# PE's three page hints in the first turn of a Gram-triangle kernel: order and places changed

## The diff under test

The three hints are placed differently, and the three never-taken branches with them. Before, each hint was marked inside a test for the first set, and its branch stood two or three lots further on, in the order second, third, fourth part. After, the hint at the third part is PE's first instruction, ahead of the wait for the identity matrix; the hint at the fourth part comes after the wait for the first lot, ahead of that lot's flips; the hint at the second part comes inside a test for the first set, ahead of the fifth lot (`range(4, 5)`). The branches stand after the third, the fifth and the last lot of a set. Of the three tests for the first set one is left.

```diff
--- before.py
+++ after.py
@@ -256,12 +256,6 @@
             (never,) = nc.alloc_registers("never", engines=[pe.engine])
             pe.reg_mov(never, 0)
 
-            def hint_in_first(s):
-                with pe.If(s == 0):
-                    pe.reg_mov(never, 0)
-                    at = pe.mark_branch_hint_location()
-                return at
-
             def never_to(part, hint):
                 here = f"short_of_{part}"
                 pe.br_ne(never, 0, on_true=part, on_false=here).branch_hint(hint)
@@ -272,21 +266,26 @@
                 nc.switch_bb(name, parent=turn)
 
             SECOND_PART, THIRD_PART, FOURTH_PART = LOT * 3 // 4, LOT // 4, LOT * 3 // 4
+            to_third = pe.mark_branch_hint_location()
             pe.wait_ge(ident_ready, 1)
+            lot_ready(0, 0)
+            pe.reg_mov(never, 0)
+            to_fourth = pe.mark_branch_hint_location()
             flip_lots(0, range(0, 1))
             with pe.Fori(0, SETS) as s:
                 turn = nc.cur_bb
-                hint = hint_in_first(s)
                 flip_lots(s, range(1, 3))
-                never_to("second_part", hint)
-                hint = hint_in_first(s)
-                flip_lots(s, range(3, 6))
-                never_to("third_part", hint)
-                hint = hint_in_first(s)
-                flip_lots(s, range(6, LOTS - 1))
+                never_to("third_part", to_third)
+                flip_lots(s, range(3, 4))
+                with pe.If(s == 0):
+                    pe.reg_mov(never, 0)
+                    to_second = pe.mark_branch_hint_location()
+                flip_lots(s, range(4, 5))
+                never_to("fourth_part", to_fourth)
+                flip_lots(s, range(5, LOTS - 1))
                 first_half_ready(s)
                 flip_lots(s, range(LOTS - 1, LOTS))
-                never_to("fourth_part", hint)
+                never_to("second_part", to_second)
                 products(0, range(0, SECOND_PART))
                 part_begins("second_part", turn)
                 products(0, range(SECOND_PART, LOT))
```

## What the kernel has to compute

```python
# r_dense_features: (2048, 64, 128) float32
_IU, _JU = np.triu_indices(64, k=1)
gram = jnp.einsum('bfd,bgd->bfg', dense_features, dense_features)
return gram[:, _IU, _JU]          # (2048, 2016)
```

## Where the time went without the edit

| | before |
|---|---|
| median of 3 runs | 231.99 us (231.2 to 232.23) |
| profiled execution, its time | 232.47 us |
| profiled execution, its span | 230.7 us |
| mean granted clock of TensorE | 0.981 |
| PE busy | 210.6 us (91%) |
| DVE busy | 174.4 us (76%) |
| ACT busy | 122.6 us (53%) |
| DMA, mean over the span | 363 GB/s |
| instruction packets, queue q8 | 4 packets, 0.07 MB |
| chain that ended last | PE 87%, DMA 5%, issue 2%, DVE 2%, SPq 1% |

### Profiler output for the unedited kernel

How to read it: one execution, slowest core, us unless ns; L and a number is a source line. 1 busy time by engine, 2 the same in 40 slices (tenths; PEclk the granted TensorE clock), 3 DMA queues, 4 the chain that set the end, 5 groups by cost and what they waited for, 6 DMA issues and landing times.

```text
span 230.7 us, 20908 instructions
## 1 busy us (share of the span) xinstructions
PE 210.6 (91%) x9224; PEld 205.4 (89%) x9224; DVE 174.4 (76%) x674; ACT 122.6 (53%) x242; POOL 67.5 (29%) x485
## 2 busy tenths in 40 slices
PE   2865699999999999999999999999999999999950
PEld 2745699999999999999999999999999999999940
DVE  0212298897969798897969797988979697988973
ACT  3550193746648292846557391937556482928440
POOL 1000015070704224070705133160706042250730
PEclk9997999999999999999999999999999999999995
DMA  6999159999999999999999999999999999997044
GB/s 223 395 415 395 38 200 399 372 407 410 402 421 380 418 417 411 406 408 416 409 417 397 402 388 412 415 410 410 399 413 405 418 412 405 411 412 311 13 169 179
DMA packets 21180, 83.83 MB, mean 363 GB/s; under 512 B 2352, under 2 KB 2608, under 8 KB 21168
## 3 DMA queue, kind: packets, MB, share of 16 engines
q1 hardware_dynamic: 21168, 83.70, 91.4%
HBM read 67.17 MB, written 16.52 MB: 363 GB/s over the span
## 4 chain that ended last, share of the span: by engine, by line
PE 87%; DMA 5%; issue 2%; DVE 2%; SPq 1%; DVEq 0%
PE flip_ps L203 47%; PE wide_ps L221 26%; PE narrow_ps L227 14%; DMA x_rows<-x_dram 5%; DVE triangles L362 2%; SPq L151 1%; DVE columns L350 0%; DVE corner L373 0%; DVEq L44 0%; DVE triangles L386 0%; DVE corner L371 0%
## 5 line engine op out<-in xcount | busy, mean ns | idle before, releaser
L203 PE MATMUL flip_ps<-ident,x_rows 128*128 128x128 f32 x1032 | 119.0, 276 | 7.3 <-DMA x_rows<-x_dram 6.9
L203 PEld LDWEIGHTS flip_ps<-ident,x_rows 128*128 128x128 f32 x1032 | 113.6, 141 | 9.3 <-issue 7.4
L140 POOL COPY triangles<-corner 128x7 f32<-128x7 f32 (+30 forms) x479 | 66.8, 198 | 156.8 <-DVE corner L373 156.8
L308 ACT ACTIVATE x_flipped<-flip_ps 128x512 f32<-128x512 f32 x192 | 101.4, 598 | 16.1 <-PE flip_ps L203 16.1
L227 PE MATMUL narrow_ps<-x_flipped 128*32 128x31 f32 x4096 | 91.7, 194 | 4.2 <-issue 4.2
L227 PEld LDWEIGHTS narrow_ps<-x_flipped 128*32 128x32 f32 x4096 | 90.5, 111 | 4.5 <-issue 4.5
L221 PE MATMUL wide_ps<-x_flipped 128*32 128x63 f32 x4096 | 92.7, 222 | 0.0
L221 PEld LDWEIGHTS wide_ps<-x_flipped 128*32 128x32 f32 x4096 | 86.8, 113 | 2.7 <-issue 2.7
L362 DVE STREAM_TRANSPOSE triangles<-columns 128x64 f32<-128x64 f32 x496 | 73.8, 209 | 2.2
L350 DVE COPY columns<-wide_ps 128x504 f32<-128x504 f32 x64 | 43.7, 683 | 31.4 <-PE wide_ps L221 29.9
L317 ACT ACTIVATE columns<-narrow_ps 128x496 f32<-128x496 f32 x32 | 18.7, 586 | 84.3 <-PE narrow_ps L227 84.3
(11 more groups left out here) (3 smaller groups left out, 0.3 us busy)
## 6 DMA issues: line engine op xcount, KB each, us to landing
x_rows<-x_dram SPq DMA_DIRECT2D x128, 512.0 KB, 7.3
out_dram<-triangles SPq DMA_DIRECT2D x15, 1008.0 KB, 8.1
out_dram<-triangles SPq DMA_DIRECT2D x1, 444.0 KB, 2.5
out_dram<-triangles SPq DMA_DIRECT2D x1, 316.0 KB, 3.0
out_dram<-triangles SPq DMA_DIRECT2D x1, 248.0 KB, 2.7
x_rows<-x_dram SPq DMA_DIRECT2D x1, 64.0 KB, 5.1
```

The source lines that it names most:

```text
L140: m = pool.tensor_copy(*packed(parity, c))
L203: t = pe.transpose(flip_ps[:, at:at + P], x_rows[:, n // BANKS, j, :], ident[:, :])
L308: act.activation(*flips_of(n), ACT.Copy).then_inc(flip_by_act, 1)
```

## Timing with the edit

Change in run time: +0.67%.

The changed kernel takes 233.28 us (median of 11 runs, 232.49 to 235.16) against 231.62 us for the kernel before in the same rounds: ratio 1.0067, 95% interval 1.0045 to 1.0088. The change made the kernel 1.7 us slower.

What follows compares the result with a forecast made beforehand. PE was taken to bound the kernel, never waiting from 28.58 us on. Removing stops and adding a clock cost gave 231.99 - 4.2 + 0.3 = 228.1 us; the forecast was 228.2 us, range 227.2 to 231.9.

Steps and rivals of the forecast that it cites:

- What bounds the kernel, and where the stops come from: Whole kernel: PE bounds it, 87% of the chain; its first-turn stops of 2.44 and 1.78 us are late program pages.
- Only one of three hints was in time before: First turn before the change: page four's hint worked (packet at 13.00); the other two fetched nothing in time.
- All three land before 20 us, 4.2 us saved: First turn: earlier, wider-spaced hints bring all three pages before 20 us, so stops of 2.44 + 1.78 us leave the chain.
- If page five's hint is lost, 2.1 us saved: First turn: page five's hint, given with the first lot, may be lost again; then only about 2.1 us saved, 229.9 us.
- The way to slower: First turn: overlapping hints replace one another, page four is lost, a third stop of 1.9 us gives 233.9; slower had 0.12.
- the clock only as something that comes back inside a stop: First stop: PE enters at half clock, which returns inside the stop; running on without it costs about 0.3 us.

## Afterwards

### Why the prediction was wrong

**The main cause.** In these traces PE's program comes in pages of about 16 KB, each eight packs of products long; pages three, four and five are entered at about packs 9, 17 and 25, and hold the branch targets `second_part`, `third_part` and `fourth_part`. Where a page was late PE stopped (3.67, 3.02 and 1.01 us in the kernel without hints). The new order makes the first turn's one timely hint name page five of PE's program instead of page four. The hint at page four, as PE's first instruction (0.82 us), brings nothing with the hint at page five behind it (4.32 us, with the first lot). Page four then comes on demand (its packet starts at 22.50, after page three was entered at 20.76 us), in a costlier place than page five did (8.37 against 6.64 us from page three to the flips of the second turn, see below). With the targets of these two hints exchanged and nothing else touched, the kernel took 231.9 us, 0.9967 of the 232.3 us of the kernel before in the same rounds (0.9938 to 0.9997), against 1.0067 (1.0045 to 1.0088) for the change: 1.0%, or 2.3 us by the two ratios (1.4 us between the two medians, which are from different rounds), for which of two pages is asked for. With the hint at page five removed the ratio was 0.9973 (0.9949 to 0.9998).

**What bounds the kernel, and where the stops come from: right.** The prediction said that PE is never idle after the first turn, and that its two stops there, named only "issue" in the profile (2.44 and 1.78 us), are late pages of program. With all hints removed there were three such stops, 3.67, 3.02 and 1.01 us, eight packs apart, and over all the traces PE went on 2.3 to 2.9 us after the start of an instruction packet. From the second turn on nothing differed: 202.1 us from there to the end both before and after. Each of the four packets of the first turn carries 0.02 MB on a queue of its own (q8).

**"Only one of three hints was in time before": right, but the wrong lesson was drawn.** The prediction read from the instruction packets (13.00 for page four, 19.75 and 24.50 on demand) that two hints had failed, and laid it to their being late and close together. Earlier places were to cure this. That a hint can bring its page ahead of its time the runs show: with page three hinted alone, at 9.74 us, its packet started at 14.75 us and PE did not stop at its entry; without hints it started at 18.25 us and the stop was 3.67 us.

**"All three land before 20 us, 4.2 us saved": the step that failed.** Giving a hint earlier did not by itself bring its page earlier: the hint at page four stood at 8.53 us before (packet at 13.00) and at 0.82 us in the change (packet on demand, 22.50). A page four hint as PE's first instruction had its packet at 8.25 us when no second hint followed. When a hint 3.5 us behind it followed (0.82 and 4.32 us in the change, 0.82 and 4.29 with the targets exchanged), it brought nothing: the packet then started at 8.0 or 8.25 us for the second hint's page, whichever of pages four and five that was. The hint at page three, ahead of the fifth lot, worked when it was alone (packet at 14.75, no stop at the entry of page three). Behind the hint at page four alone the next packet started at 18.25, and PE stopped 3.12 us there. So the three hints got in each other's way, and one page was gained, as before: the stops, forecast to lose 4.2 us, went from 4.22 to 4.82 us in the traces.

**"If page five's hint is lost, 2.1 us saved": wrong in the same step.** The prediction reasoned from the old place of the first hint, which had failed with the first lot, that the new hint at that point was the doubtful one. It was the one that worked. The hint ahead of it was lost.

**The way to slower: its first step was right, its sum only by chance near.** It said that overlapping hints replace one another and page four is lost, and priced that as a third stop of 1.9 us (233.9 us). Page four was lost (PE stopped 1.85 us at its entry), and came by 8.25 us once the second hint was taken out; by what mechanism the second undid the first was not shown. There was no third stop, since page five was there, so that 233.9 lies close to the measured 233.28 us is luck. I should have given this case the larger chance: the kernel before already showed two of three hints lost.

**Where the 1.7 us are.** In the profiled pair products begin 1.06 us earlier, the stops are 0.60 us longer, and the products without the stops take 1.01 us more (8.33 against 7.32 us): 0.55 us in sum, which is the difference of the starts of the second turn. The product term is the clock. In a trace with the granted clock at 1.00 throughout, this work took 6.20 us. In the changed kernel the granted clock was 0.50 from 21.5 to 23.3 and from 25.2 to 27.5 us while PE worked (about 2.1 us lost, 8.33 - 6.20). Before, it was 0.50 from 17.5 to 20 us (about 1.1 us, 7.32 - 6.20). The prediction had counted the clock only as something that comes back inside a stop. The clock alone is not the cause: in the five runs of the changed kernel with a mean granted clock of 0.983 to 0.989, no lower than in the profiled run of before (0.981), the times were still 232.49 to 233.28 us.

The stretch from PE's going on at page three to the flips of the second turn leaves out when the products began. It is 8.37 us in the changed kernel (20.76 to 29.13). It is 6.64 us with the two targets exchanged and 6.63 us with page four hinted by the first instruction and page three two lots later, and in both of these the clock fell after the first stop as well; where it stayed at 1.00 from there on it was 6.14 us (the kernel before) and 5.82 us (no hint at page five). So page four on demand instead of page five costs 1.7 us where the clock falls in either case, and 2.2 us against the kernel before. The second stop by itself hides this (1.85 us against 1.78 before), since the page ahead of it ran at half clock in the changed kernel, in 2.58 us instead of about 1.4, and covered more of the wait.

The page asked for on demand also came later for page four: in the changed kernel its packet started 1.7 us after page three was entered, with loads still at 385 to 418 GB/s up to 22.5 us. With the two targets exchanged, page five's packet started 0.45 us after page four was entered (23.55), as the loads ran out (115 GB/s from 23.5 to 24), and that stop was 0.76 us instead of 1.85. That loads are what delays the packet was read from these traces and not tested by itself. The profiled pair differs by 1.1 us less than the medians; the profiled execution of before was 0.85 us slower than its median, and its products began late.

**What stays open.** Why the first hint's packet starts only at about 8 us, and whether the third hint of the changed kernel is dropped or only put off. In its case both would give the packet at 18.25 us, where page three's packet started without any hint too. Why products began earlier (15.98 against 17.04 us) was not pursued; the profiled run of before waited 1.81 us for a load just ahead of its last flips, the changed kernel did not, and in the kernel without hints products began at 15.34 us. Why the clock fell after the first stop in some traces and not in others is open too.

### What to carry to other kernels

Count what a prefetch hint brought, by the packets on the instruction queue and by the place of each stop in the instruction count, before adding or moving one: here three hints never brought more than one page ahead of its time. Of two hints 3.5 us apart one was served here, and which page it named decided (0.9967 with page four, 1.0067 with page five), so try the targets one by one, and leave out a hint with which another's page no longer comes, or whose page goes ahead of the one needed next. That the page to ask for is the one whose demand fetch falls into the busiest stretch of loads fits these traces but was not tested. This kernel stopped for pages in the first turn alone, so all of it is worth a few microseconds at the start.

### What the runs showed of the hardware

- In two traces the first hint (0.82 us) was followed by another 3.5 us later and brought nothing: with page four then page five hinted, page five came; with page five then page four, page four came; with the second removed, the first one's page came. The packet started at 8.0 to 8.25 us in all three. A hint so close behind does not always do this: in the kernel before, the hint at page four (8.53 us) was followed by one at 12.32 us and its page came, with the packet at 13.00.
- A hint can do harm: with page four hinted first and page five at 12.79 us, both pages came, but page three waited behind page five (packets at 18.5 and 22.75 us), one stop of 7.37 us, 1.0145 of the kernel before (1.0103 to 1.0187), no better than with no hints at all (1.011, 1.0061 to 1.0159).
- Taking a stop away at one page can give it back at the next: with page three hinted alone the stop of 3.67 us at its entry vanished, and the one at page four grew from 3.02 to 4.37 us.
- After an idle stretch of 3 us that PE had entered at full clock, the granted clock fell within half a microsecond of its going on (17.79 to 20.76 idle, 0.54 from 21.0 to 21.5, then 0.50), and stayed there for over 5 us across a second stop. In the kernel without the hint at page five, with stops of 3.12 and 1.48 us, it did not fall, so a stop of this length does not always cost the clock.
